# Low halves of attention weights made by an adding DMA, and one table set for exponential and logarithm

## What was changed

The input weights lie in DRAM in the order of the partitions. A GpSimd DMA loads a unit's weights straight into the high tile in fp32r, rounded as they land. ScalarE (GpSimd for a stage's first unit) writes the negated high half into the low tile, and a second DMA of the same weights adds onto it, which leaves weight minus high. In the first wide attention the output weights go the same way, with VectorE negating; in the last, ScalarE keeps their high halves and VectorE subtracts, where GpSimd did. The tiles of the input weights have two slots in the first wide attention and three in the last. The standard deviation's reciprocal is exp(-0.5 ln(var + eps)) in place of a square root and a reciprocal, and the table set with both functions is loaded by hand once, and again around the SiLU stage.

```diff
+EXP_AND_LN, SILU = "natural_log_exp_and_others", "silu_and_others"
 # LayerNorm.vector / .scalar
-        nc.vector.reciprocal(self.rstd[:, :, 0], self.std[:, :]).then_inc(self.rstd_ready, 1)
-        nc.scalar.activation(self.std[:, :], self.moments[:, :, 1], ACT.Sqrt, bias=self.core.eps[:, 0:1])\
-            .then_inc(self.std_ready, 1)
+        nc.scalar.activation(self.log_var[:, :], self.moments[:, :, 1], ACT.Ln, bias=self.core.eps[:, 0:1])\
+            .then_inc(self.log_var_ready, 1)
+        act.wait_ge(self.log_var_ready, 1)
+        nc.scalar.activation(self.rstd[:, :, 0], self.log_var[:, :], ACT.Exp, scale=-0.5).then_inc(self.rstd_ready, 1)
 # WideWeights
+        self.slots = 2 if linear else 3
+    def load_high_in(self, pool, w):
+        pool.dma_start(self.w_in[0][:, w % self.slots, :, :], self.core.dram[f"{self.name}_w_in"][w])\
+            .then_inc(self.in_high[w % self.slots], 16)
+    def add_in(self, pool, w):
+        pool.wait_ge(self.in_negated, C * (w + 1))
+        pool.dma_start(self.w_in[1][:, w % self.slots, :, :], self.core.dram[f"{self.name}_w_in"][w],
+                       accum_op=ALU.add, max_dma_last_dim=4 * C * self.QKV // 2)\
+            .then_inc(self.in_low[w % self.slots], 16)
+    def add_out(self, pool, w):
+        pool.dma_start(self.w_out[1][:, w % 2, :, :], self.core.dram[f"{self.name}_w_o"][w], accum_op=ALU.add)\
+            .then_inc(self.out_low[w % 2], 16)
+    def negate_first(self, pool):
+        self.wait_high_in(pool, 0)
+        for c in range(C):
+            self.core.nc.gpsimd.tensor_scalar(self.w_in[1][:, 0, c, :], self.w_in[0].bitcast(F32)[:, 0, c, :], -1.0,
+                                              None, ALU.mult).then_inc(self.in_negated, 1)
+        self.add_in(pool, 0)
...
 # gated_attention (first wide), GpSimd
             for u in units:
+                if u >= 2:
+                    load_high_out(u)
                 if u + 1 < UNITS:
                     cross(u + 1)
+                if u + AHEAD < UNITS:
+                    weights.add_in(pool, u + AHEAD)
+                if u + 1 < UNITS:
                     normalise_q(u + 1)
+                if u + AHEAD + 1 < UNITS:
+                    load_high_in(u + AHEAD + 1)
+                add_out(u)
                 if u + 1 < UNITS:
-                    high_out(u)
-                    split_out(u, 1)
                     round_heads(u)
-                    split_out(u, 0)
 # VectorE
-            def split_in(w, chunks):
-                for c in chunks:
-                    dve.wait_ge(in_high_ready, C * w + c + 1)
-                    nc.vector.tensor_tensor(w_in[1][:, c, :], weights.w_in[:, w % 2, c, :],
-                                            w_in[0].bitcast(F32)[:, c, :], ALU.subtract).then_inc(in_split, 1)
+            def negate_out(w):
+                weights.wait_out(dve, w)
+                nc.vector.tensor_scalar(w_out[1][:, w % 2, :, :], w_out[0].bitcast(F32)[:, w % 2, :, :], -1.0, None,
+                                        ALU.mult).then_inc(out_negated, 1)
 # ScalarE
+            def negate_in(w, chunks):
+                weights.wait_high_in(act, w)
+                for c in chunks:
+                    nc.scalar.mul(w_in[1][:, w % 2, c, :], w_in[0].bitcast(F32)[:, w % 2, c, :], -1.0)\
+                        .then_inc(weights.in_negated, 1)
 # TensorE
-                pe.wait_ge(in_split, C * (w + 1))
+                weights.wait_in(pe, w)
...
 # causal_attention (last wide), GpSimd
+            def load_high_in(w):
+                summed["kv"].wait_full(pool, w - slots)
+                weights.load_high_in(pool, w)
+            weights.add_in(pool, 1)
+            weights.add_in(pool, 2)
+            load_high_in(3)
+            for u in units:
+                if u + 3 < UNITS:
+                    weights.add_in(pool, u + 3)
+                if u + 4 < UNITS:
+                    load_high_in(u + 4)
 # VectorE, once in each unit; its four subtractions of the input weights go
+                split_out(u)
...
 # routed_ffn, the stage ahead of a wide attention, GpSimd
+            if following:
+                following.load_high(pool)
...
+            if following:
+                following.negate_first(pool)
```

More of the change, by code:

```diff
@@ L327, in load_constants @@
 def load_constants(core, following):
-    dram, loaded = core.dram, core.loaded
+    nc, dram, loaded = core.nc, core.dram, core.loaded
     with ExitStack() as ctx:
@@ L340, in _ @@
             sp.wait_ge(loaded, 16 * 5)
+        @block.scalar
+        def _(act):
+            nc.scalar.preload_act_table_set(EXP_AND_LN)
 def store_result(core):
@@ L386, in __init__ @@
         L = Layer(core, ctx, f"{name}_weights", side)
-        self.w_in = L.sb("w_in", [P, 2, C, self.QKV])
-        self.w_out = L.sb("w_out", [P, 2, GROUP, D])
+        self.slots = 2 if linear else 3
+        self.w_in = [L.sb(f"w_in_{part}", [P, self.slots, C, self.QKV], F32R) for part in ("high", "low")]
+        if linear:
+            self.w_out = [L.sb(f"w_out_{part}", [P, 2, GROUP, D], F32R) for part in ("high", "low")]
+        else:
+            self.w_out = L.sb("w_out", [P, 2, GROUP, D])
         if linear:
@@ L398, in __init__ @@
             self.select = L.sb("select", [P, TPS, P])
-        self.in_loaded = [L.sem(f"in_loaded{k}") for k in range(2)]
+        self.in_high = [L.sem(f"in_high{k}") for k in range(self.slots)]
+        self.in_low = [L.sem(f"in_low{k}") for k in range(self.slots)]
+        self.in_negated = L.sem("in_negated")
+        if linear:
+            self.out_low = [L.sem(f"out_low{k}") for k in range(2)]
         self.out_loaded = [L.sem(f"out_loaded{k}") for k in range(2)]
@@ L402, in __init__, with load_out, load_high @@
         self.n_tables = 4
[L404 to L410, removed]
+    def load_high_in(self, pool, w):
[6 more added lines that the diff above has]
+            .then_inc(self.in_low[w % self.slots], 16)
+    def load_out(self, eng, w):
+        tile = self.w_out[0] if self.linear else self.w_out
+        eng.dma_start(tile[:, w % 2, :, :], self.core.dram[f"{self.name}_w_o"][w])\
+            .then_inc(self.out_loaded[w % 2], 16)
+    def add_out(self, pool, w):
+        pool.dma_start(self.w_out[1][:, w % 2, :, :], self.core.dram[f"{self.name}_w_o"][w], accum_op=ALU.add)\
+            .then_inc(self.out_low[w % 2], 16)
+    def load_high(self, pool):
+        for w in range(2):
+            self.load_high_in(pool, w)
+            if self.linear:
+                self.load_out(pool, w)
+        if not self.linear:
+            self.load_high_in(pool, 2)
+    def negate_first(self, pool):
[4 more added lines that the diff above has]
+        self.add_in(pool, 0)
     def load(self, sp):
@@ L493, in gated_attention @@
         xT = [L.sb(f"xT_{part}", [P, C, S], F32R) for part in ("high", "low")]
-        w_in = [L.sb(f"w_in_{part}", [P, C, QKV], F32R) for part in ("high", "low")]
-        w_out = [L.sb(f"w_out_{part}", [P, GROUP, D], F32R) for part in ("high", "low")]
+        w_in, w_out = weights.w_in, weights.w_out
         qk = L.sb("qk", [P, TPS, RN])
@@ L576, in _, with load_high_out, add_out @@
         def _(sp):
[L577 to L587, removed]
+            weights.wait_in(sp, 2)
+            following.load(sp)
         @block.gpsimd
         def _(pool):
[L591 to L605, removed]
+            def load_high_in(w):
+                if w >= 2:
+                    summed[0].wait_full(pool, "kv", w - 2)
+                weights.load_high_in(pool, w)
+            def load_high_out(w):
+                wait_projected(pool, w - 2)
+                weights.load_out(pool, w)
+            def add_out(w):
+                pool.wait_ge(out_negated, w + 1)
+                weights.add_out(pool, w)
             def cross(w):
@@ L1053, in take_turned @@
                             .then_inc(scores[0].emptied, 1)
-            high_in(0, [0, 1])
             ln.scalar(act)
-            high_in(0, [2, 3])
             for t in BOTH:
                 high_xT(t)
+            negate_in(1, range(C))
             take_keys_values(0)
@@ L1130, in project_kv @@
                                             [x[:, c, t * P:(t + 1) * P] for x in xT],
-                                            [p[:, c, QN:QKV] for p in w_in], c == 0, c == C - 1)
+                                            [p[:, w % 2, c, QN:QKV] for p in w_in], c == 0, c == C - 1)
                 last.then_inc(k.filled, 1)
@@ L1212, in project_out @@
                 k = summed[1 - t]
-                pe.wait_ge(out_split, GROUP * (u + 1))
+                pe.wait_ge(weights.out_low[u % 2], 16 * (u // 2 + 1))
                 pe.wait_ge(out_f32, TPS * u + t + 1)
@@ L1216, in project_out @@
                 for h in range(GROUP):
-                    last = split_matmul(nc, k.tile[:, :], [outT[:, t, h, :]], [p[:, h, :] for p in w_out],
```

(48 more changed lines are left out.)

110 lines of the change are left out of this document (27 added, 83 removed).

## The computation

```
# L1_attn (B 1, N 256, HID 512; H 32, KVH 8, D 128)
q, k, v = x @ Wq, x @ Wk, x @ Wv         # Wq 512x4096, Wk, Wv 512x1024
out = sliding window softmax attention and gated linear attention, both halved and added
y   = out @ Wo                           # Wo 4096x512
# L3_attn: the same projections, rotary embedding, causal softmax(q k') v, then Wo
def _layernorm(x, axis=-1, eps=1e-05):
    m = jnp.mean(x, axis=axis, keepdims=True)
    v = jnp.var(x, axis=axis, keepdims=True)
    return (x - m) / jnp.sqrt(v + eps)
```

## Baseline

| what | us |
|---|---|
| time of the kernel, median of 3 runs (lowest to highest) | 733.4 (726.6 to 748.3) |
| span of the profiled execution, slowest core (all cores) | 714.0 (699.4 to 714.0) |
| TensorE busy | 611.4 (86%) |
| VectorE busy | 490.9 (69%) |
| ScalarE busy | 435.1 (61%) |
| GpSimd busy | 173.1 (24%) |
| DMA of one unit's input weights, 1536 KB, issue to landing | 9.0 |
| DMA of one unit's output weights, 1024 KB, issue to landing | 9.1 |

### Profiler output for the unedited kernel

The page is one execution under the profiler, slowest core; times in us unless marked ns, Lnnn a source line. Parts: engine busy times, 40 slices in busy tenths (PEclk is TensorE's granted clock), DMA queues, the critical chain, the costliest instruction groups (busy, mean ns, idle before and its releaser), DMA issues. The chain is left out here.

```text
span 714.0 us, 11287 instructions; the slowest of 8 cores (699.4 to 714.0 us)
## 1 busy us (share of the span) xinstructions
PE 611.4 (86%) x3510; PEld 511.9 (72%) x3510; DVE 490.9 (69%) x1370; ACT 435.1 (61%) x1219; POOL 173.1 (24%) x148
## 2 busy tenths in 40 slices
PE   4799986586989889898977899889998889999775
PEld 2488844476979778797955799658884678888652
DVE  3688635779888886968965664418864689999523
ACT  1589623968868685867763653239861577676532
POOL 4500010106244342606230000100000034345520
PEclk9979999899868777776989999997999899999989
DMA  7400075089350404011000930200007584451100
GB/s 196 145 2 3 1 238 173 14 161 322 112 145 4 147 1 148 1 59 34 27 1 0 263 150 1 62 6 1 2 1 238 205 281 148 162 194 59 60 0 16
DMA packets 35258, 67.51 MB, mean 95 GB/s; under 512 B 8848, under 2 KB 11024, under 8 KB 35072
## 3 DMA queue, kind: packets, MB, share of 16 engines
q1 hardware_dynamic: 35200, 66.80, 30.4%
HBM read 66.53 MB, written 0.26 MB: 94 GB/s over the span
## 5 line engine op out<-in xcount | busy, mean ns | idle before, releaser
L2295 POOL TENSOR_TENSOR L_attn_w_out_low<-L_attn_weights_w_out,L_attn_w_out_high 128x512 fp32r<-128x512 f32 x32 | 53.8, 1707 | 173.7 <-ACT L_attn_w_out_high L2405 173.7
L96 PE MATMUL L_attn_summed<-L_attn_w_in_high,L_attn_xT_high 128*128 128x256 f32 (+1 forms) x128 | 52.6, 411 | 21.5 <-DVE X L832 13.1
L1582 ACT ACTIVATE L_attn_probs<-L_attn_masked,L_attn_neg_max 128x128 f32<-128x128 f32 (+1 forms) x128 | 58.0, 463 | 0.3
L1692 PE MATMUL L_attn_heads_out<-L_attn_probsT,L_attn_v_pad 128*128 128x128 f32 x384 | 53.7, 279 | 0.0
L96 PE MATMUL L_attn_summed<-L_attn_w_in_high,L_attn_xT_low 128*128 128x256 f32 (+1 forms) x128 | 50.5, 394 | 0.0
L96 PE MATMUL L_attn_summed<-L_attn_w_in_low,L_attn_xT_high 128*128 128x256 f32 (+1 forms) x128 | 50.2, 392 | 0.0
L96 PEld LDWEIGHTS L_attn_summed<-L_attn_w_in_high,L_attn_xT_high 128*128 128x128 f32 x128 | 29.6, 231 | 26.9 <-DVE L_attn_w_in_low L667 21.4
L1692 PEld LDWEIGHTS L_attn_heads_out<-L_attn_probsT,L_attn_v_pad 128*128 128x128 f32 x384 | 48.8, 196 | 0.0
L1494 DVE CUSTOM_DVE_ANT_0 L_attn_masked<-L_attn_scores,mask 128x128 f32<-128x128 f32 (+1 forms) x128 | 40.6, 353 | 6.7 <-PE L_attn_scores L1667 6.4
L604 POOL TENSOR_TENSOR L_attn_w_out_low<-L_attn_weights_w_out,L_attn_w_out_high 128x512 fp32r<-128x512 f32 x28 | 38.0, 1378 | 0.6
L1667 PE MATMUL L_attn_scores<-L_attn_kT,L_attn_qT 128*128 128x128 f32 (+1 forms) x128 | 35.8, 365 | 2.0 <-DVE L_attn_neg_max L1494 2.0
(11 more groups left out here) (297 smaller groups left out, 1883.9 us busy)
## 6 DMA issues: line engine op xcount, KB each, us to landing
L_attn_weights_w_in<-in_L_attn_w_in SPq DMA_DIRECT2D x16, 1536.0 KB, 9.0
L_attn_weights_w_out<-in_L_attn_w_o SPq DMA_DIRECT2D x16, 1024.0 KB, 9.1
L_ffn_weights_w<-in_L_ffn_w SPq DMA_DIRECT2D x3, 1024.0 KB, 10.6
L_ffn_weights_w_in<-in_L_ffn_gate_w SPq DMA_DIRECT2D x1, 2752.0 KB, 14.6
L_ffn_weights_w_in<-in_L_ffn_up_w SPq DMA_DIRECT2D x1, 2752.0 KB, 20.8
L_ffn_w_down<-in_L_ffn_down_w SPq DMA_DIRECT2D x1, 2560.0 KB, 12.8
L_attn_weights_w_o<-in_L_attn_w_o SPq DMA_DIRECT2D x2, 1024.0 KB, 15.5
L_attn_weights_q_pad<-in_L_attn_q_pad SPq DMA_DIRECT2D x1, 2048.0 KB, 13.7
```

Of the source, the lines that this page charges most:

```text
L96: last = nc.tensor.matmul(out, a, b, start=start and n == 0, stop=stop and n == len(pairs) - 1)
L1582: nc.scalar.activation(probs[:, k, SPAN[t]], masked[:, k, SPAN[t]], ACT.Exp, bias=neg_max[:, h, t:t + 1], scale=-1.0, accum_out=total[:, h ...
L1692: last = nc.tensor.matmul(heads_out[quarter % 2][:, t * P:(t + 1) * P], values, probsT[:, h % KEPT, block_at:block_at + P], start=(at == 0 ...
L2295: nc.gpsimd.tensor_tensor(w_out[1][:, w % 2, h, :], weights.w_out[:, w % 2, h, :], w_out[0].bitcast(F32)[:, w % 2, h, :], ALU.subtract).th ...
```

## Measured

The edit cost 6.0% of the run time.

The kernel now takes 771.7 us (median of 4 runs, 766.1 to 776.5), where the kernel before took 735.1 us beside it. The ratio is 1.060, with a 95% interval of 1.042 to 1.078: slower by 6%.

The account below looks back on a forecast made before the run. The prediction took TensorE's idle time in the two wide attentions, 28.4 and 15 us, as the most to be saved. It took 18 and 5 us off 733.4 us, giving 710.4 us, predicted as 710 us with a range of 692 to 742 us.

Parts of the forecast that it names:

- Of the 28.4 us I expect 18 back: First wide attention: TensorE idles at most 28.4 us, mostly ending on VectorE; dropping its subtractions saves 18 us.
- Of the 15 us, 5: Last wide attention: TensorE idles 15 us in the window read; the change saves 5 us of it.
- The DMA share goes from 0.35 to 0.70, in the last from 0.39 to 0.62: Both wide attentions: weights travelling twice raise the DMA share to 0.70 in the first and 0.62 in the last.
- if an adding byte costs what a plain one does: Condition on the estimated DMA shares of 0.70 and 0.62 in the first and last wide attentions.
- the strongest way to the other side: Both wide attentions: adding bytes cost two or more times as much, TensorE waits for weights; near 760 us, no own chance.
- The normalisations give nothing: Normalisations: 0 us saved, since their table loads sit where ScalarE waits for the stage to open anyway.

Follow-up runs that it names:

- the tables alone: The kernel before with the new reciprocal standard deviation and tables loaded, without any adding DMA: 725.5 us, against 729.8 us for the kernel before.

## Afterwards

### Why the prediction was wrong

**The outcome and its main cause.** The forecast was 710 us, faster; measured were 771.7 us, 6% slower. The main cause is a ring of waits in the last wide attention: load of the high half, negation on ScalarE, adding DMA, and only behind it on GpSimd's queue the next load. One turn took 22.7 us where a unit had taken 14.5, so the attention took 183.9 us in place of 143.1. TensorE's idle time there rose from 19.1 to 49.1 us, and its granted clock fell from 0.95 to 0.85, which made the same products some 11 us longer. With two steps of GpSimd's order swapped, so that the load goes ahead of the add and waits only for its slot, the same bytes took 14 to 15.5 us a unit and the attention 156.0 us; with three quarters of each add left out, 152.6 us. With the last attention put back whole the kernel took 707.6 us.

**"Of the 28.4 us I expect 18 back" in the first wide attention.** Projections no longer wait for VectorE's subtractions or for the addition into X behind them, as forecast, and the attention took 244.2 us in place of 270.4. The idle time of TensorE fell there from 49.5 to 30.8 us (medians over the cores), so by 18.7 us, close to the 18. This closeness is in part luck: the window that I read from ended 50 us before the stage did on that core and showed 28.4 us of the 41.7 that it had in all, and 2.2 of the 18.7 us come with the tables alone. The sum had no term at all for the other 8 us, TensorE's busy time, which fell as its granted clock rose from 0.89 to 0.93. In five further kernels that kept this attention's change the clock was 0.94 or 0.95, and with the tables alone changed 0.90, so the rise goes with the adding DMAs; why was not tried. A unit takes some 30 us there, and GpSimd's other work puts the next load some 10 us behind the adding DMA, where it lands after 8.9 us. I take this to be why no ring closed in that attention; no run tried it.

**"Of the 15 us, 5" in the last wide attention.** This is the step that failed first. I read it as TensorE's idle time, from which work taken off VectorE could only give something back, and I had the longest chain of the new scheme in the diff: a load must land before the negation, the negation must be done before the adding DMA, and that must land before the projection. I never put those legs beside the length of a unit, which was 14.5 us. The sum with the durations that I had, 9.0 us for a plain load, 3.4 us for four negations (0.85 us for a like copy) and 9 us or more for the add, is over 21 us, which fits only if loads run ahead, and the order of GpSimd's queue does not let them. In place of 5 us less the attention took 40.8 us more: in each turn ScalarE stood still for up to 12.4 us in front of the copies that TensorE's scores need, until a load had landed that stood behind the adding DMA of the unit before.

**"The DMA share goes from 0.35 to 0.70, in the last from 0.39 to 0.62."** In the two windows that these shares were read from, the kernel after has 0.75 and 0.66, both a little above the forecast. The condition "if an adding byte costs what a plain one does" did not hold: by an estimate further down an added byte takes 1.6 times the DMA time of a loaded one. Taking a share below one for harmless was the larger error, since transfers fly in bursts. A load issued right behind an adding DMA needed 15.6 us to land; with three quarters of the add gone it needed 9.0 us, and issued ahead of the add 9.9 us. In one turn of the ring on core 1 the DMA share was 1.01 for the first 9.2 us and 0.00 for the 3 us behind the landing. I had named late weights as the strongest way to the other side, at 760 us, with a chance of 0.17 for all ways to be slower, but as a matter of bytes in the first attention; it came by the order of waits in the last.

The Trainium skill, "DMA: Bandwidth & Descriptors", in its section "SWDGE vs HWDGE vs iDMA", says that DMAs started by different engines end up on the same 16 DMA engines, which take turns between them. The traces agree: the 1024 KB of output weights in the last attention, which SyncE starts, landed after 4.9 us with three quarters of GpSimd's adds gone, after 5.9 us in the kernel after, and after 7.3 us when GpSimd's loads and adds followed each other closely.

**What the forecast left out: the close of a stage.** The stages ahead of the two wide attentions took 32.9 and 34.8 us in place of 18.0 and 17.1, together 32.6 us, nearly as much as the main cause. GpSimd negates the first unit's weights there for 8.4 us, behind a load, and then issues an adding DMA, and the next stage opened 12.5 us later, some 3 us after that DMA's last bytes. Nothing in the kernel's text makes the close wait for it. With that DMA issued as the first thing of the attention the two stages took 23.4 and 24.3 us, and the attentions 5.6 and 6.0 us more.

**"The normalisations give nothing."** They gave nothing and cost 4 us in one place. With the tables alone changed, the gated ffn took 70.6 us in place of 66.5. Its ScalarE now does the normalisation and loads the SiLU table (1.28 us) ahead of the casts of the first weights, and VectorE, as before, subtracts those weights before it normalises; so the normalised rows begin 6.0 us after the stage opens and not 3.3 (382.95 against 376.93 us on core 1; 382.86 against 379.59 before). The rest of the 4 us was not traced.

The Trainium skill, "ScalarE: Activation LUTs", in its section "Table sets: the hidden batching unit", says that one set holds both the exponential and the logarithm, so that going from one to the other needs a single load. The trace agrees: the 16 loads of 1.28 us in the first wide attention are gone. With the tables alone changed the attention took 2.8 us less, out of the 20.5 us that the loads had cost ScalarE. TensorE's projections waited for VectorE, not for ScalarE, in the kernel before, which fits this; that it is the reason was not tried.

### What to carry to other kernels

Where work goes from an engine to a DMA in two steps, write down the ring that the steps and the queue make (load, landing, touch, second DMA, landing, and what the next load stands behind) and put its length beside one unit of the loop: in the attention with units of 30 us the change paid, in the one with units of 14.5 us the ring became the new pace, at shares of the DMA engines of 0.64 to 0.68. Issue a load that waits only for a free slot ahead of one that waits for work. A busy share of 0.6 in the DMA engines is no slack for a transfer that someone stands still for. When TensorE stands idle more, look at its granted clock as well: a quarter of the last attention's loss came that way. And do not leave a GpSimd DMA in flight at the close of a stage that does not need it.

### What the runs showed of the hardware that was not expected

- A stage whose GpSimd had just issued a DMA opened the next one 12.5 us later; with that DMA moved behind the boundary, 4.5 us after GpSimd's last work.
- A load of 1536 KB on GpSimd's queue landed after 15.6 us when it was issued 0.7 us behind an adding DMA of the same size, and after 9.9 us when it was issued ahead of it.
- An adding byte costs more DMA time than a loading one. In the stretch of 565 to 690 us, in the last attention on core 1, GpSimd's queue moved 18.27 MB at a share of 59.5% with full adds, and 10.22 MB at 28.5% with a quarter of them: 8.05 MB of adds took 31.0%, so 3.9% for one MB. Taking that off, the 7.9 MB of five loads are left with some 19.4%, or 2.5% for one MB. The ratio of the two, an estimate from these four numbers, is 1.6.
- GpSimd needed 8.42 us to negate four tiles of 128x768, where ScalarE took 3.04 us.
